# A mixer and a mixture of experts on one core: the opening of the mixer rearranged, and the residual folded into the expert sum

## The chip, the core and the metric

The kernel is one program on one core of a Trainium2 chip. The core has a matrix engine (TensorE, PE in the profile), three engines for elementwise work (VectorE or DVE, ScalarE or ACT, GpSimd or POOL), a queue engine (SyncE or SP), and 16 DMA engines that move data between the device memory and the on-chip memory. The metric is the device time of one execution in microseconds (us); lower is better.

## The reference

The input x is 4 sequences of 512 tokens of width 512, in float32. A conditioning vector c gives six rows per sequence. Cut to what matters:

```
mod = silu(c) @ wmod -> sa, ca, ga, sb, cb, gb     # each [4, 1, 512]
ga, gb = sign * max(|.|, 0.25)                     # never near zero
h = layernorm(x) * (1 + ca) + sa
proj = (h @ W_in) * mup ; z, xBC, dt = split(proj) # mup: one factor per column
xBC = silu(causal conv of 4 taps); state-space scan over 64 heads -> y
g = y * silu(z); g = g * rsqrt(mean(g^2) + eps) * norm_w
x = x + ga * (g @ W_out)                           # called x2 below
h = layernorm(x) * (1 + cb) + sb
x = x + gb * MoE(h)                                # 32 experts, top 4, inner width 256
```

## The kernel before, in words

The kernel has two functions, `mixer` (L167) and `experts` (L1251).

**The mixer** works on 16 chunks of 128 tokens; two chunks are a unit. All five engines follow one order that is written out as steps n (`ALL_STEPS`, from -16), eight steps for a chunk, sixteen for a unit. In a step, `ahead_at` names the work done ahead for the next unit (transposes of h, the projection tiles "ch" and "z" in pairs, dt, its sums "cum" and "cumT", the transposes "turn"), and `chunk_at` the work on the present chunk. Each engine runs through the steps in its own loop and in order; semaphores join them. Steps -16 to -1 have no present chunk: they prepare unit 0. From step 0 on, every step has two matrix products on PE that make the decay arguments (`arg(n + 2)`, L490), a ReLU and an exponential on ACT (L759, L764), a mask product M on DVE (L1179) and the eight heads' products on PE (`heads(n)`, L506). M has three buffers.

The opening of the mixer before: ACT issues eight small loads first and then applies SiLU to c (L655). One of the loads takes the factors mup as single elements into columns. PE makes the rows for sa and ca (`mod_rows(range(2))`, L617), DVE copies them (`mod_row`), PE turns them into columns. The columns of W_in that make z are loaded, multiplied on DVE with their factors (`scale_z`, L986, steps -14 and -13), stored in a device tensor zw_d, and all z tiles of all units load from there. The other four rows are made on PE at the end of step -9 and worked up on DVE in steps -8 and -7 (L930 to L940); in step -6 DVE builds tables (`tables`, L993 and L999) and SP stores the four rows in a device tensor mod_d; at step -5 SP loads W_out and the broadcast rows (`mod_load`, L369). In steps 0 to 3 DVE multiplies the eight slices of W_out by half the norm weight (`scale_out`, L1005).

The layout of banks, ACT's ring of tanh tiles and the weight ring of three tiles come from `plan_banks`, `plan_tanh` and `plan_weights`. SP's weight loads wait until the tile that used the buffer has been computed.

At the end of each chunk c, DVE makes x2 (`residual_sum`, L1164 and L1168) and its statistics, POOL the reciprocal deviation (`norm2`, L867 and L868), DVE the normalised rows (L1210), and POOL the affine part h2 (L871, L872). SP stores x2 in a device tensor x2_d (L455) and h2 in h2_d (L458).

**The experts** function has a routing block (which token goes to which expert), the expert loop, and a last block. In the routing block SP clears two device tensors acc_d[0] and acc_d[1] (L1378), each as large as the result. In the expert loop POOL gathers 128 rows a slot, PE multiplies them with the expert's weights (L1673, L1689) and POOL adds the result rows to acc_d[0] or acc_d[1] in turn (L1631). Behind the last weight load SP loads gb and all of x2 (xr). The last block loads both sums for the four sequences (ya on SP, L1788; yb on ACT, L1794), and DVE computes in halves of 128x1024: ya + yb (L1811), times gb (L1814), plus xr (L1818); ACT stores each half (L1798).

Of the kernel before, what the change touches and what calls it, by code (L numbers as in the profile page):

```python
# [7 lines left out]
F32 = mybir.dt.float32  # L8
# [8 lines left out]
P = 128  # L17
BATCH, SEQ, HID = 4, 512, 512
KH = HID // P
DI = 1024  # L20
# [146 lines left out]
def mixer(nc, x, cT, wmod, w_in, w_out, convp, vecs, mup, nw, dcol, gwT,  # L167
          mod_d, cum_d, zw_d, x2_d, h2_d, bank, ident, upto, ones, tv, ti):
# [4 lines left out]
    with ExitStack() as ctx:  # L173
# [3 lines left out]
        def sem(name):  # L177
# [7 lines left out]
        mupc = sb("mupc", [P, NCH])  # L185
# [35 lines left out]
        x2 = sb("x2", [P, HID])  # L221
        h2 = sb("h2", [P, HID])
# [16 lines left out]
        mod_at = {j: (slice(32 * (j % 2 if j < 2 else j - 2), 32 * (j % 2 if j < 2 else j - 2) + BATCH), int(j > 1))  # L239
                  for j in range(6)}  # L240
# [5 lines left out]
        wm += [zs[0][:, :, :].rearrange("p (k a) t -> p k (a t)", k=KH)]  # L246
        zw = [x_t[0][:, :, :].rearrange("p q (a n) -> p (q a) n", n=HID),
              xdt[0][:, :, :].rearrange("p (k h) c -> p k (h c)", k=KH)]
        mupz = ecx
# [7 lines left out]
        s_mupc = sem("s_mupc")  # L257
        s_cvp = sem("s_cvp")
# [6 lines left out]
        s_mupz = sem("s_mupz")  # L265
        s_zw = [sem(f"s_zw{i}") for i in range(2)]
        s_zscaled = sem("s_zscaled")
        s_zw_d = sem("s_zw_d")
# [48 lines left out]
        s_x2b = sem("s_x2b")  # L317
        s_sx = sem("s_sx")
# [30 lines left out]
        with nc.Block() as block:  # L349
            @block.sync  # L350
            def _(sp):
                def weight_load(i):
# [14 lines left out]
                def mod_load(b):  # L367
                    for j, dst in ((2, ga_b), (4, cb_b), (3, sb_b)):
# [39 lines left out]
                for i in range(2):  # L408
                    sp.dma_start(zw[i], w_in[:, :, i * HID:(i + 1) * HID]).then_inc(s_zw[i], 16)
                weight_load(2)  # L410
                for j in range(2, 6):
                    sp.dma_start(wm[j], wmod[j]).then_inc(s_wm[j], 16)

                pending = 3
                for n in ALL_STEPS:
                    c, a = divmod(n, NG)
                    u, s = divmod(n, STEPS)
                    if n in (-14, -13):
                        sp.wait_ge(s_zscaled, 2 * (n + 15))
                        for k in range(2):  # L420
                            sp.dma_start(zw_d[2 * (n + 14) + k], zw[n + 14][:, :, k * UT:(k + 1) * UT]).then_inc(s_zw_d, 16)
                    if n == -6:
                        sp.wait_ge(s_row, 1)
                        for j in range(2, 6):
                            rows, i = mod_at[j]
# [1434 lines left out]
```

## Time and profile before

| what | value |
|---|---|
| time, median of 3 runs | 1376.32 us (1373.14 to 1380.41) |
| time of the profiled execution | 1379.3 us |
| its span, first to last instruction | 1377.6 us |
| mean granted TensorE clock, share of full | 0.924 |
| PE busy | 1187.6 us, 86% of the span |
| DVE busy | 878.1 us, 64% |
| ACT busy | 606.7 us, 44% |
| POOL busy | 442.8 us, 32% |
| DMA traffic | 216.17 MB, mean 157 GB/s |

The mixer runs from 0 to about 784 us, the routing block to about 831 us, the expert loop to about 1338 us and the last block to the end. A busy share over the whole span mixes these four, so the rows below are of single stretches.

### The profile page before, as it was taken

The page shows a single profiled execution, that of the slowest core. Times are in us where ns is not written, and L with a number is a line of the kernel's source. Part 1 is how long each engine was busy: PE and PEld are TensorE (multiplying, and loading weights), DVE is VectorE, ACT ScalarE, POOL GpSimd, SP SyncE. Part 2 cuts the span into 40 slices and gives each one's busy share as a digit, 9 for nine tenths or more (in the row PEclk, how much of TensorE's full clock was granted, in tenths as well). Part 3 has the DMA queues.
Part 4 walks back from the last instruction along what each step waited for, and adds up shares of the span by engine and source line. Part 5 has one row for each costly group of instructions (what it writes and reads, how often), then busy time and mean ns, then how long its engine had stood idle before and what let it go on. Part 6 is the DMA issues. An engine that isn't in the chain of part 4 may idle for free. (4 is left out here: it accounts for less than half of the span.)

```text
span 1377.6 us, 21044 instructions
## 1 busy us (share of the span) xinstructions
PE 1187.6 (86%) x6582; PEld 719.4 (52%) x6582; DVE 878.1 (64%) x1645; ACT 606.7 (44%) x1289; POOL 442.8 (32%) x408
## 2 busy tenths in 40 slices
PE   4679999989999989999897447999999999999950
PEld 2456566665666656666564234444444444444420
DVE  3768868698687885977866483444444444444427
ACT  1346666756668565776565122222222222222210
POOL 3021222332314224142143222444444444444420
PEclk8879999999999999999997657999999999999985
DMA  9452222332224223232210297968897998955558
GB/s 334 141 187 64 63 80 86 110 90 61 85 86 126 70 76 89 87 96 68 77 51 26 93 350 303 321 144 229 275 342 217 330 282 242 280 94 91 95 107 329
DMA packets 97249, 216.17 MB, mean 157 GB/s; under 512 B 18912, under 2 KB 43744, under 8 KB 92144
## 3 DMA queue, kind: packets, MB, share of 16 engines
q1 hardware_dynamic: 71696, 159.59, 33.9%
q0 software_dynamic: 18848, 46.02, 15.6%
q10 hardware_dynamic: 6592, 9.13, 1.9%
q8 instruction: 61, 1.00, 0.3%
q14 instruction: 52, 0.43, 0.1%
HBM read 168.26 MB, written 46.45 MB: 156 GB/s over the span
## 5 line engine op out<-in xcount | busy, mean ns | idle before, releaser
L1673 PE MATMUL bank<-wr,xT 128*128 x672 | 303.0, 593 | 0.2 <-issue 0.2
L528 PE MATMUL bank<-hT,wring 128*128 128x256 f32 x1152 | 285.3, 400 | 13.7 <-DVE sq L1150 5.5
L528 PEld LDWEIGHTS bank<-hT,wring 128*128 128x128 f32 x1152 | 223.2, 200 | 55.8 <-issue 14.9
L1673 PEld LDWEIGHTS bank<-wr,xT 128*128 128x128 f32 x672 | 127.8, 191 | 160.4 <-issue 160.4
L1631 POOL DMA_INDIRECT acc_d<-yo,idx x82 | 130.1, 1587 | 242.2 <-DVE yo L1762 242.2
L1740 DVE TENSOR_TENSOR gu<-bank,br 128x512 f32<-128x512 f32 x84 | 58.1, 691 | 219.5 <-PE bank L1673 219.5
L1179 DVE TENSOR_TENSOR M<-M,cbm 128x1024 f32<-128x1024 f32 x128 | 165.7, 1294 | 36.4 <-ACT M L764 35.3
L759 ACT ACTIVATE M<-bank 128x512 f32<-128x512 f32 x256 | 139.1, 600 | 105.2 <-PE bank L490 105.2
L1722 ACT ACTIVATE at<-bank 128x256 f32<-128x256 f32 x83 | 31.8, 383 | 337.9 <-PE bank L1680 337.9
L1689 PE MATMUL bank<-wr,at 128*128 x328 | 154.3, 593 | 0.0
L764 ACT ACTIVATE M<-M 128x512 f32<-128x512 f32 x256 | 148.5, 641 | 0.0
L598 PE MATMUL bank<-wout,yg 128*128 128x512 f32 x256 | 119.0, 608 | 0.0
L506 PE MATMUL bank<-M,xdt 128*32 128x128 f32 x2048 | 87.2, 291 | 28.4 <-DVE M L1179 28.0
L1624 POOL DMA_INDIRECT xg<-h_d,idx x88 | 87.3, 992 | 66.1 <-POOLq L1344 27.4
L1058 DVE SCALAR_TENSOR_TENSOR cv<-pre,cvp,cv 128x256 f32<-128x256 f32 x240 | 98.3, 477 | 5.3 <-ACT cv L705 5.2
L863 POOL TENSOR_TENSOR rms<-ss,mhalf 128x1 f32<-128x1 f32 x16 | 18.7, 1171 | 212.8 <-DVE ss L1111 212.8
L506 PEld LDWEIGHTS bank<-M,xdt 128*32 128x32 f32 x2048 | 50.7, 113 | 60.6 <-issue 36.9
L1689 PEld LDWEIGHTS bank<-wr,at 128*128 128x128 f32 x328 | 55.9, 191 | 39.2 <-issue 39.2
L598 PEld LDWEIGHTS bank<-wout,yg 128*128 128x128 f32 x256 | 46.4, 191 | 52.6 <-issue 52.3
L871 POOL TENSOR_TENSOR h<-h,cb_b 128x512 f32<-128x512 f32 x16 | 25.1, 1570 | 127.2 <-DVE h L1210 127.2
L702 ACT ACTIVATE pre<-bank 128x512 f32<-128x512 f32 x40 | 23.9, 598 | 95.3 <-DVE BC L1071 45.6
L490 PE MATMUL bank<-mv,st 15*128 15x512 bf16 x256 | 53.6, 393 | 9.5 <-ACT M L759 6.8
(238 smaller groups left out, 1629.5 us busy)
## 6 DMA issues: line engine op xcount, KB each, us to landing
wr<-in_wexp SPq DMA_DIRECT2D x32, 1536.0 KB, 9.3
wring<-in_w_in SPq DMA_DIRECT2D x40, 512.0 KB, 4.5
wring<-zw_d SPq DMA_DIRECT2D x32, 512.0 KB, 3.6
br<-in_bexp SPq DMA_DIRECT2D x32, 512.0 KB, 10.6
acc_d<-zero SPq DMA_DIRECT2D x2, 4352.0 KB, 19.0
x_in<-in_x SPq DMA_DIRECT2D x8, 512.0 KB, 5.0
x<-in_x SPq DMA_DIRECT2D x16, 256.0 KB, 4.5
x_d<-x SPq DMA_DIRECT2D x16, 256.0 KB, 4.6
```

The costliest lines, as they stand in the source:

```text
L506: last = nc.tensor.matmul(t[32 * pair:32 * (pair + 1), :], rows[:, col:col + 2 * HD], M[n % 3][:, i * P:(i + 1) * P], start=(odd == 0), st ...
L528: last = nc.tensor.matmul(t[:, side * UT:(side + 1) * UT], w[:, k, side * P:(side + 1) * P], hT[:, k, :], start=(k == 0), stop=(k == KH - 1))
L598: last = nc.tensor.matmul(t[:, :], yg[:, u % 2, k, :], wout[:, k, :], start=(k == 0), stop=(k == 7))
L759: nc.scalar.activation(M[m % 3][:, i * 512:(i + 1) * 512], bank[i][:, :], ACT.Relu, scale=-1.0).then_inc(s_neg, 1)
L764: nc.scalar.activation(now, now, ACT.Exp, scale=-1.0).then_inc(s_exp, 1)
L1058: ins = nc.vector.scalar_tensor_tensor(out=cv[i % 3][:, side, :], in0=pre[tile[2]][:, side, tap:tap + UT], scalar=cvp[:, c, tap:tap + 1], ...
L1179: nc.vector.tensor_tensor(heads, heads, cbm[c % 2][:, :].rearrange("p (o t) -> p o t", o=1) .broadcast_to([P, GRP, P]), ALU.mult).then_inc ...
L1624: pool.indirect_dma_start(xg[s % 4][:, :], None, h2_d, rows(s)).then_inc(gathered[s % 4], 16)
L1631: pool.indirect_dma_start(acc_d[s % 2], rows(s), yo[s % 4][:, :], None, compute_op=ALU.add).then_inc(scattered[s % 2], 16)
L1673: product = nc.tensor.matmul(GUB[c][:, :], xT[c][:, k * P:(k + 1) * P], part(wr, rings[u + LAG], k * 2 * FF, 2 * FF), start=(k == 0), stop ...
L1689: product = nc.tensor.matmul(YB[c][:, :], at[c][:, k * P:(k + 1) * P], part(wr, rings[u], GU + k * HID, HID), start=(k == 0), stop=(k == 1))
L1740: nc.vector.tensor_tensor(gu[c][:, :], GUB[c][:, :], part(br, rings[u + LAG], 0, 2 * FF), ALU.add).then_inc(gu_read, 1)
```

## The change

The diff has two parts.

**In the mixer's opening**, z is no longer pre-scaled. The z tiles load W_in as it is; tanh takes the factor as a scale per partition, `halfz`, in two operations of half the tile; the sum of squares weighs its terms with the squared factors (`sqw` in place of ones); W_out's slices are multiplied with norm weight times half the factor, on ACT, one in each of the steps -2 to 5. The tensor zw_d with its two stores, two loads and four DVE operations goes. The factors come in as 18 rows of 128 and are transposed by one PE instruction. ACT issues two loads in all ahead of SiLU's wait besides the vector row, and the other four loads after it. The loads of wmod 2 to 5 move from the opening list into steps -13 to -10, one each; the PE rows 2 to 5 move from the end of step -9 to the end of step -1; their DVE work moves from steps -8 and -7 to steps 0 (row 2), 1 (rows 3 and 4) and 2 (row 5); their store on SP moves from step -6 to step 4, the broadcast loads from -5 to 5; W_out's load goes from -5 to -6; `tables` goes ahead of the step loop.

**For the residual**, DVE makes one more row, 1/gb (a reciprocal of 4x512), stored as a seventh part of mod_d and loaded broadcast into `rg_b`. In every chunk POOL multiplies x2 with it (x2g, 128x512) between L868 and L871, and SP stores x2g straight into acc_d[0] in place of x2 into x2_d. The routing block clears only acc_d[1] and the spare rows of acc_d[0]. The last block has (ya + yb) times gb and nothing more; xr and its four loads go.

```diff
@@ SP
-                        src = zw_d[tile[2]]
+                        src = w_in[:, :, tile[2] * UT:(tile[2] + 1) * UT]
...
-                    for j, dst in ((2, ga_b), (4, cb_b), (3, sb_b)):
+                    for j, dst in ((2, ga_b), (4, cb_b), (3, sb_b), (6, rg_b)):
...
-                for i in range(2):
-                    sp.dma_start(zw[i], w_in[:, :, i * HID:(i + 1) * HID]).then_inc(s_zw[i], 16)
                 weight_load(2)
-                for j in range(2, 6):
-                    sp.dma_start(wm[j], wmod[j]).then_inc(s_wm[j], 16)
...
-                    if n in (-14, -13):
-                        sp.wait_ge(s_zscaled, 2 * (n + 15))
-                        for k in range(2):
-                            sp.dma_start(zw_d[2 * (n + 14) + k], zw[n + 14][:, :, k * UT:(k + 1) * UT]).then_inc(s_zw_d, 16)
+                    if -13 <= n <= -10:
+                        if n == -10:
+                            sp.wait_ge(s_mod, 2)
+                        sp.dma_start(wm[n + 15], wmod[n + 15]).then_inc(s_wm[n + 15], 16)
                     if n == -6:
+                        sp.dma_start(wout[:, :, :], w_out).then_inc(s_wo, 16)
+                    if n == 4:
                         sp.wait_ge(s_row, 1)
...
-                    if n == -5:
-                        sp.wait_ge(s_rows, 64)
-                        sp.dma_start(wout[:, :, :], w_out).then_inc(s_wo, 16)
+                        sp.dma_start(mod_d[:, 6 * HID:], x2[mod_at[5][0], :]).then_inc(s_rows, 16)
+                    if n == 5:
+                        sp.wait_ge(s_rows, 80)
                         mod_load(0)
                         residual(0)
...
-                        sp.wait_ge(s_x2b, c)
-                        sp.dma_start(x2_d[(c - 1) * P:c * P, :], x2[:, :]).then_inc(s_sx, 16)
+                        sp.wait_ge(s_x2g, c)
+                        sp.dma_start(acc_d[0][(c - 1) * P:c * P, :], x2g[:, :]).then_inc(s_sx, 16)
@@ PE
+                pe.wait_ge(s_const, 5)
+                pe.wait_ge(s_mupc, 16)
+                nc.tensor.transpose(bank[1][:, 0:8 + NCH], mup18[:, :], ident[0:8 + NCH, 0:8 + NCH]).then_inc(s_mupT, 1)
...
-                    if n == -9:
+                    if n == -1:
                         mod_rows(range(2, 6))
@@ ACT
+                        for side in range(2):
+                            j = 2 * tile[2] + side
+                            ins = nc.scalar.activation(half[:, side, :], t[:, side * UT:(side + 1) * UT], ACT.Tanh,
+                                                       scale=halfz[:, j:j + 1])
...
+                    if -2 <= m < 6:
+                        if m == -2:
+                            act.wait_ge(s_wo, 16)
+                            act.wait_ge(s_scaled, 3)
+                        nc.scalar.activation(wout[:, m + 2, :], wout[:, m + 2, :], ACT.Copy,
+                                             scale=nwc[:, m + 2:m + 3]).then_inc(s_wout, 1)
@@ POOL, norm2
+                    pool.wait_ge(s_x2b, c + 1)
+                    pool.wait_ge(s_bc, 64 * (c // NQ + 1))
+                    if c:
+                        pool.wait_ge(s_sx, 16 * c)
+                    nc.gpsimd.tensor_tensor(x2g[:, :], x2[:, :], rg_b[:, :], ALU.mult).then_inc(s_x2g, 1)
@@ DVE
+                            nc.vector.reciprocal(sgn, row).then_inc(s_row, 1)
...
-                    if n in (-14, -13):
-                        scale_z(n + 14)
-                    if n in (-8, -7):
-                        mod_row(2 * n + 18)
-                        mod_row(2 * n + 19)
-                    if n == -6:
-                        tables()
-                    if 0 <= n < 4:
-                        scale_out(2 * n)
-                        scale_out(2 * n + 1)
+                    if 0 <= n < 3:
+                        for j in ((2,), (3, 4), (5,))[n]:
+                            mod_row(j)
@@ routing, SP
-                    for i in range(2):
-                        sp.dma_start(acc_d[i].rearrange("(n p) d -> p n d", p=P),
+                    sp.dma_start(acc_d[0][NT * P:, :], zero[:, 0:HID]).then_inc(zeroed, 16)
+                    sp.dma_start(acc_d[1].rearrange("(n p) d -> p n d", p=P),
...
@@ last block, DVE
-                                                    gb[:, b:b + 1, :].broadcast_to([P, 2, HID]), ALU.mult).then_inc(c_scaled, 1)
-                        for i in range(2):
-                            dve.wait_ge(c_scaled, 2 * b + i + 1)
-                            nc.vector.tensor_tensor(half(ya, b, i), half(ya, b, i), xr[:, b, 2 * i:2 * i + 2, :], ALU.add).then_inc(c_done, 1)
+                                                    gb[:, b:b + 1, :].broadcast_to([P, 2, HID]), ALU.mult).then_inc(c_done, 1)
```

## Rows read from the trace of the kernel before

**Rows 1.** Windows: stretch, length, busy PE, PEld, DVE, ACT, POOL, clock, DMA share, GB/s.

```profile
400.00:600.00 200.00, 184.90 (x1396) 125.72 (x1395) 157.96 (x298) 133.33 (x268) 56.15 (x56) 0.97 0.28 81
...
824.00:828.00 4.00, 3.78 (x18) 3.62 (x19) 3.76 (x10) 2.13 (x4) 0.00 (x0) 0.50 0.05 18
1100.00:1300.00 200.00, 200.00 (x619) 99.37 (x618) 96.09 (x207) 51.00 (x138) 87.79 (x69) 1.00 0.72 187
```

**Rows 2.** Chain of waits, end of the span: start, us, what.

```profile
1351.38 2.27 DVE ya L1818 x2
```

**Rows 3.** Windows of the last block, same columns as rows 1.

```profile
1338.00:1342.00 4.00, 0.00 (x0) 0.00 (x0) 0.00 (x0) 0.00 (x0) 0.00 (x0) 0.50 0.72 200
1342.00:1366.00 24.00, 0.00 (x0) 0.00 (x0) 19.25 (x17) 0.00 (x0) 0.00 (x0) 0.50 1.05 392
1366.00:1374.00 8.00, 0.00 (x0) 0.00 (x0) 8.00 (x8) 0.00 (x0) 0.00 (x0) 0.50 0.45 170
```

**Rows 4.** Timeline of the start, PE: start, duration, operation, idle before and releaser.

```profile
13.07 1.01 PE L617 MATMUL bank<-yg,sct 128*4 128x512 f32 x1 [13.07 <-ACT sct L655]
```

**Rows 5.** DMA issues: count, KB each, median us from issue to landing.

```profile
cum_d<-parts SPq DMA_DIRECT2D x8, 96.0 KB, 2.1
...
xdt<-in_wmod SPq DMA_DIRECT2D x1, 1024.0 KB, 10.3
```

**Rows 6.** Timeline of DVE, steps before 0.

```profile
32.35 0.29 DVE L1127 TENSOR_TENSOR dt<-bank,vrow 128x128 f32<-128x128 f32 x1 [4.21 <-PE bank L537]
...
53.14 0.68 DVE L934 TENSOR_SCALAR x<-bank 4x512 f32<-4x512 f32 x1 [3.33 <-PE bank L617]
...
66.72 1.86 DVE L993 CAST head_of<-ident 32x256 bf16<-32x256 f32 x6
68.62 2.46 DVE L999 COPY mv<-M 15x4096 bf16<-15x4096 bf16 x2
...
72.63 0.42 DVE L1148 CAST parts<-bank 64x256 bf16<-64x256 f32 x1
```

**Rows 7.** Timeline of PE, steps before 0.

```profile
49.51 0.59 PE L617 MATMUL bank<-zs,sct 128*4 128x512 f32 x1
...
73.55 3.78 PE L528 MATMUL bank<-hT,wring 128*128 128x256 f32 x8 [5.51 <-DVE sq L1150]
...
88.11 0.39 PE L490 MATMUL bank<-mv,st 15*128 15x512 bf16 x2 [2.46 <-DMA st<-cum_d]
```

**Rows 8.** Timeline of SP's queue, steps before 0.

```profile
75.46 0.51 SPq L374 DMA_DIRECT2D cum_d<-parts  x1
80.92 1.29 SPq L381 DMA_DIRECT2D px<-cum_d  x3
```

**Rows 9.** Timeline of PE, steps 0 to 3.

```profile
96.40 0.39 PE L490 MATMUL bank<-mv,st 15*128 15x512 bf16 x2
...
105.08 1.08 PE L506 MATMUL bank<-M,xdt 128*32 128x128 f32 x16 [0.33 <-DVE M L1179]
```

**Rows 10.** Groups of DVE instructions by form: busy us, mean ns, idle before.

```profile
L1179 DVE TENSOR_TENSOR M<-M,cbm 128x1024 f32<-128x1024 f32 x128 | 165.7, 1294 | 36.4 <-ACT M L764 35.3
...
L1013 DVE RECIPROCAL soft<-soft 128x128 f32<-128x128 f32 x8 | 7.6, 953 | 0.3
```

**Rows 11.** Timeline of POOL and DVE around 751 us.

```profile
750.15 2.36 POOL L859 TENSOR_TENSOR yg<-yg,Dx 128x1024 f32<-128x1024 f32 x1
...
751.07 2.00 DVE L1168 TENSOR_TENSOR x<-x,h 128x512 f32<-128x512 f32 x1
```

**Rows 12.** Groups of POOL instructions by form.

```profile
L871 POOL TENSOR_TENSOR h<-h,cb_b 128x512 f32<-128x512 f32 x16 | 25.1, 1570 | 127.2 <-DVE h L1210 127.2
```

**Rows 13.** Timeline of POOL, last chunk.

```profile
777.07 1.26 POOL L871 TENSOR_TENSOR h<-h,cb_b 128x512 f32<-128x512 f32 x1 [0.73 <-DVE h L1210]
```

**Rows 14.** Groups of ACT instructions by form.

```profile
L788 ACT ACTIVATE Dx<-cv,dc 128x256 f32<-128x256 f32 x64 | 28.9, 504 | 6.4 <-DVE cv L1071 6.4
L711 ACT ACTIVATE th<-bank 128x512 f32<-128x512 f32 x32 | 19.2, 601 | 14.4 <-PE bank L528 14.4
```

More of the change, by code:

```diff
@@ L167, in mixer @@
 def mixer(nc, x, cT, wmod, w_in, w_out, convp, vecs, mup, nw, dcol, gwT,
-          mod_d, cum_d, zw_d, x2_d, h2_d, bank, ident, upto, ones, tv, ti):
+          mod_d, cum_d, acc_d, h2_d, bank, ident, upto, ones, tv, ti):
     place, tanhs, weights = plan_banks(), plan_tanh(), plan_weights()
@@ L184, in mixer @@
         cvp = sb("cvp", [P, NCH, TAPS + 1])
[L185 removed]
+        mup18 = sb("mup18", [8 + NCH, P])
+        mupc = sb("mupc", [P, 8 + NCH])
+        halfz = sb("halfz", [P, 8])
+        sqw = sb("sqw", [P, 8, 32])
         nwc = sb("nwc", [P, 8])
@@ L221, in mixer @@
         x2 = sb("x2", [P, HID])
+        rg_b = sb("rg_b", [P, HID])
+        x2g = sb("x2g", [P, HID])
         h2 = sb("h2", [P, HID])
@@ L238, in mixer @@
         h2T = soft
-        mod_at = {j: (slice(32 * (j % 2 if j < 2 else j - 2), 32 * (j % 2 if j < 2 else j - 2) + BATCH), int(j > 1))
-                  for j in range(6)}
+        mod_at = {0: (slice(0, BATCH), sb_b, 0), 1: (slice(32, 32 + BATCH), sb_b, 0)}
+        mod_at.update({j: (slice(32 * (j - 2), 32 * (j - 2) + BATCH), h2, 3) for j in range(2, 6)})
         wm = [yg[:, :, :, :].rearrange("p i (k a) t -> p (i k) (a t)", a=4)]
@@ L257, in mixer @@
         s_mupc = sem("s_mupc")
+        s_mupd = sem("s_mupd")
+        s_mupT = sem("s_mupT")
+        s_cols_in = sem("s_cols_in")
         s_cvp = sem("s_cvp")
@@ L264, in mixer @@
         s_wdt = sem("s_wdt")
[L265 to L268, printed above, removed]
         s_wo = sem("s_wo")
@@ L435, in _ @@
                     while pending < len(weights) and weights[pending - TRIO] in closes(n):
-                        if weights[pending][0] == "zpair" and pending < STEPS:
-                            sp.wait_ge(s_zw_d, 64)
                         weight_load(pending)
@@ L615, in mod_rows @@
                         for j in js:
-                            rows, i = mod_at[j]
+                            rows, tile, i = mod_at[j]
                             last = nc.tensor.matmul(bank[i][rows, :], sct[:, k, :], wm[j][:, k, :], start=(k == 0),
@@ L624, in _ @@
                 pe.wait_ge(s_row2, 2)
-                pe.wait_ge(s_const, 5)
                 for j in range(2):
-                    rows, i = mod_at[j]
+                    rows, tile, i = mod_at[j]
                     for k in range(KH):
-                        last = nc.tensor.transpose(bank[2 + j][:, 4 * k:4 * k + 4],
-                                                   wout[rows, i, P * k:P * (k + 1)], ident[rows, rows])
+                        last = nc.tensor.transpose(bank[2 + j][:, 4 * k:4 * k + 4], tile[rows, P * k:P * (k + 1)],
+                                                   ident[rows, rows])
                 last.then_inc(s_modT, 1)
@@ L710, in leave @@
                         t = filled(act, tile)
-                        nc.scalar.activation(half[:, :, :].rearrange("p i t -> p (i t)"), t[:, :], ACT.Tanh,
-                                             scale=0.5).then_inc(s_th, 1)
+                        for side in range(2):
+                            j = 2 * tile[2] + side
+                            ins = nc.scalar.activation(half[:, side, :], t[:, side * UT:(side + 1) * UT], ACT.Tanh,
+                                                       scale=halfz[:, j:j + 1])
+                        ins.then_inc(s_th, 1)
                     elif kind == "turn":
                         p = name[2]
-                        if u == 0 and p:
-                            act.wait_ge(s_zw_d, 64)
                         if u >= 2:
@@ L925, in mod_row @@
                 def mod_row(j):
-                    rows, i = mod_at[j]
-                    row, t, sgn = wout[rows, i, :], bank[i][rows, :], x2[rows, :]
+                    rows, tile, i = mod_at[j]
+                    row, t, sgn = tile[rows, :], bank[i][rows, :], x2[rows, :]
                     dve.wait_ge(s_mod, j + 1)
```

91 lines of the change are left out of this document (36 added, 55 removed).

## The prediction

> **What bounds the kernel now.** I read the windows first, because the busy shares of the whole span mix four parts. In the middle of the mixer PE is busy for 184.9 of 200 us and in the expert loop for 200 of 200 [rows 1]. So in the loop nothing that the change takes from DMA or DVE is worth anything, and in the middle of the mixer PE can lose but hardly gain. The routing block ends on DVE's index arithmetic at 831 us, and the DMA engines have already fallen to a share of 0.05 at 824 [rows 1]; half of the clearing of acc_d can go without moving that end. That leaves the two ends of the program. The chain of waits, followed back from the last instruction, is an unbroken row of DVE operations on ya, 2.27 us for two [rows 2]. The windows of the last block show a second limit close beneath it: the DMA engines run at a share of 1.05 and 392 GB/s from 1342 to 1366 us [rows 3]. At the opening the timelines of DVE, PE and SP have to be read side by side; from 49 to 77 us DVE has work that nobody downstream is waiting for, and the work they do wait for stands behind it.
>
> **The last block.** Eight additions of xr go, 1.14 us each: 9.1 us of the DVE chain [rows 2]. The DMA engines must still bring 8.39 MB of sums and take away 4.19 MB of results, 12.58 MB. By 1366 us they had moved 4 x 0.200 + 24 x 0.392 = 10.21 MB, and in the eight us after it only 1.36 MB, because they waited for DVE's last halves [rows 3]. Without that wait the other 2.37 MB take 6.0 us at 392 GB/s, to 1372.0; with 0.9 us for the last completion the span ends at 1372.9 and not 1377.6, **4.7 us less**. DVE is not in the way then: the loads are complete at 1338 + 4 + 7.59 MB / 0.392 = 1361.4 us, and four operations of a batch end at 1366. The bounds are 3 us (stores start only behind the yb loads on ACT's queue, with gaps) and 9.1 us (the traffic hides).
>
> **The loads and stores between.** xr's 4.19 MB came under the expert loop, where PE never waited: 0. x2g's store to acc_d[0] is as large as x2's was: 0. The missing 4.2 MB of clearing: 0, as said. The gb loads stay.
>
> **The opening, what it gains.** (a) ACT starts SiLU after three load issues instead of eight, so PE's first products no longer wait for ACT until 13.07 us [rows 4]. They then wait for the second part of wmod, issued at 2.2 us and landing 10.3 us later at 12.5 [rows 5], a little earlier without the scattered load of the factors beside it. Bounds 0.5 and 3 us; I take 1.5, as that queue loses traffic too. (b) Between 49.8 and 72.63 us DVE has, in its order: 3.33 us of waiting for PE's rows 2 to 5 [rows 6]; row 2, five operations of 0.68 (0.70 from one to the next), 3.5; row 3, 0.7; row 4, 0.7; row 5, 3.5; tables, 1.86 and 2.46 us [rows 6]. All of it stands ahead of the first `parts` copy at 72.63 [rows 6], from which the decay arguments come. It sums to 16.1 us. Some 0.8 comes back, since DVE would now reach the fourth pair of projection tiles before ACT has left it. With (a) the copy comes 16.8 us earlier. `tables` now runs in the stretch where DVE multiplied z's columns (4.7 us, gone) and still had 4.21 us to spare before 32.35 [rows 6], so it costs nothing there. (c) The store of `parts`, issued at 75.46, held its reader back until 80.92 [rows 8], 5.5 us against a median of 2.1 for the eight of them [rows 5], since W_out's 2 MB were in front of it. W_out is now loaded some 12 us ahead of it. But PE's z tiles, which start at 73.55 behind DVE [rows 7], lead by 16.8 us only, and PE lost just 2.46 us at 88.11 to that load [rows 7]. So I take 2.0 of it. The first decay argument, at 88.11, comes **18.8 us earlier**. Bounds 12 and 21.
>
> **The opening, what it gives back.** The block of rows 2 to 5 is not gone: it now stands in steps -1 to 2. In the time of the old trace: PE makes argument 2 at 96.40 [rows 9]; now the rows' products stand ahead of it, 3.6 us (49.51 to 53.1 [rows 7]), so DVE can begin row 2 at 100.0. It reached this point at 93 and waits; behind it in its queue are M(1), M(2) and M(3), and PE's heads wait for those. DVE then does row 2 (3.5), M(1) (1.2), the gating of z (0.7), rows 3 and 4 (1.4), M(2) (1.2), row 5 (3.5) with its reciprocal, and M(3) (1.2). The trace has a reciprocal of 128 columns, 0.953 us [rows 10]; this one has 512 on four partitions. Bounds are 0.7, if it costs what other operations of 512 columns do, and 3.8 in proportion; I take 3.8, since a reciprocal of 128 columns already costs more than a plain operation of 512. The sum is 16.5, so M(3) is ready at 116.5. Before, PE started the heads of step 3 at 105.08, also straight behind DVE [rows 9]. That is **11.4 us later**. After that step PE has its state products and new projection tiles and runs without a wait, so the delay stays. The scaling of W_out, eight operations, leaves DVE in the same steps; it was in the old 105.08 already. On ACT it finds room, which idles in these steps. Opening in all: 18.8 - 11.4 = **7.4 us earlier**. SP waits at step 4 for DVE's row 5, but its next weight load waits for a later PE tile anyway; mod_load lands well ahead of step 12.
>
> **The steady mixer.** Tanh of z becomes two operations of 256 columns. Such a one takes 0.504 us against 0.601 for 512 [rows 14], so it costs at most 0.4 us x 32 = 13 us of ACT, which is busy for 133 of 200 us [rows 1] and ahead of PE; between 0 and 6 us of time, I take 0. POOL gets x2g, 128x512, 1.26 us as L871 takes when alone [rows 13]. POOL idles 127.2 us over 16 chunks in exactly this place [rows 12], 8 us a chunk, so POOL has room. DVE is the question: at 750.15 POOL multiplied for 2.36 us, and DVE's addition, issued at 751.07, took 2.00 us instead of the 0.69 of a free one [rows 11]; it ran when POOL was done. So x2g takes 1.26 us from DVE too. The Trainium skill (SBUF — State Buffer, "Who interferes with whom") says the two engines hold a shared port pair exclusively, and that an operation of DVE with two SBUF inputs is blocked in full by a GpSimd operation that reads SBUF; by this rule, with the row's 1.26 us and all of it passed on, the sixteen would cost 20 us. In this case's trace the 2.00 us agree. Whether PE feels it depends on M's lead. In the middle of the mixer M comes 2 to 3 us ahead of its use; I charge a tenth of 15 x 1.26, 1.8 us. In the last chunk nothing hides it: POOL had only 0.73 us before L871 [rows 13], x2g and DVE's L1210 go one after the other, and h2 comes 1.2 us later. **3.0 us lost**; bounds 1 and 20.
>
> **Sum.** 1379.3 (the profiled execution, with span 1377.6) - 7.4 - 4.7 + 3.0 = 1370.2. It lay 0.2% above the median of the runs, so the same 9.1 us from 1376.3 give **1367.2 us**.
>
> **Rivals.**
> - *Rows 2 to 5 cost nothing in their new place.* For it: ACT runs ahead there, and PE's clock is low anyway. Against it: three M's stand behind them in DVE's order, and M has only three buffers. Then the opening keeps 18.8: 1376.3 - 18.8 - 4.7 + 3.0 = 1355.8.
> - *The opening nets nothing*: the rows cost as much as they gain, because DVE's operations in steps 0 to 3 also meet POOL's, or the lead is only 12. Then only the last block is left: 1376.3 - 4.7 + 3.0 = 1374.6.
> - *The last block is DVE's alone*: the transfers hide, all 9.1 us come: 1362.8. Against it is the share of 1.05 [rows 3].
> - *x2g holds DVE, and PE follows, in every chunk* (slower). Place: steps 5 of each chunk, M behind x2g. Price 16 x 1.26 = 20.2: 1376.3 - 7.4 - 4.7 + 20.2 = 1384.4. It decides from the point where PE takes on more than 12 of these 20 us. For it: DVE is busy for 158 of 200 us and blocked in full [rows 1, 11]. Against it: M's lead of over 1.26 us in mid-mixer.
> - *The diff doesn't do what it says*, for instance a wait moved with the loads that keeps z's tiles late. I see none: z's loads have only the buffer's wait.
>
> **How the numbers follow.** Forecast 0.47; rows free 0.13; opening nothing 0.20; last block in full 0.12; x2g held throughout 0.08. A measurement of this kernel can tell about 0.5%, 7 us, from no change: faster means below 1369.4. Of the forecast's own range (1361 to 1372) some three quarters lie below it, 0.36; with rows free and last block in full, 0.61, and 0.01 of the third. Within 0.5%: 0.11 of the forecast, 0.18 of the third, 0.01 of the x2g case, 0.30. Slower: 0.08. The range takes in the first two rivals: 1355 to 1376.
>
> **What would show it.** Right: the first L490 at 69 to 70 us; a DVE stretch with row 5 and a reciprocal of 3 to 4 us, and PE's heads of step 3 at about 97 us behind M; the last block 35 us from its first load to the end, with DVE waiting for loads between its batches; the routing block as long as before. Wrong: steps 3 to 120 of the mixer longer by more than 6 us (x2g), a reciprocal under 1 us or the heads of step 3 before 90 (rows free), the DMA share in the last block below 0.9.

## The result and the profile after

The changed kernel takes **1368.64 us** (median of 5 runs, 1368.04 to 1371.74) against 1376.32 for the kernel before, a ratio of 0.9935 (95% interval 0.991 to 0.996; the ratio is not the quotient of the two medians, which is 0.9944). The forecast was 1367.2. The profiled execution took 1368.04 us, with a span of 1366.3: 11.3 less than the 1377.6 before. The execution profiled before lay 3.0 above its median and this one 0.6 below, so the traces differ by more than the medians, which differ by 7.7. Timed once more, the changed kernel gave 1369.56 us and 0.9943 (0.9925 to 0.9962).

The page of the changed kernel, busy time and DMA traffic. Before, PE had 1187.6 us, POOL 442.8 and the DMA engines 216.17 MB.

```profile
PE 1182.3 (87%) x6583; PEld 715.7 (52%) x6583; DVE 869.8 (64%) x1629; ACT 618.4 (45%) x1329; POOL 466.0 (34%) x424
...
DMA packets 101380, 204.12 MB, mean 149 GB/s; under 512 B 17517, under 2 KB 56703, under 8 KB 96275
```

The opening, timeline of PE (start, duration, operation, idle time before and what ended it). The lines answer to [rows 4, 7, 9].

```profile
12.25 1.01 PE L617 MATMUL bank<-yg,sct 128*4 128x512 f32 x1 [7.55 <-DMA xdt<-in_wmod]
...
69.60 0.39 PE L486 MATMUL bank<-mv,st 15*128 15x512 bf16 x2 [0.51 <-DMA st<-cum_d]
69.92 3.72 PE L526 MATMUL bank<-hT,wring 128*128 128x256 f32 x16
...
79.75 0.39 PE L486 MATMUL bank<-mv,st 15*128 15x512 bf16 x2
...
86.57 1.08 PE L504 MATMUL bank<-M,xdt 128*32 128x128 f32 x16 [4.51 <-DVE M L1183]
...
89.86 1.08 PE L504 MATMUL bank<-M,xdt 128*32 128x128 f32 x16 [1.67 <-DVE M L1183]
...
97.86 1.08 PE L504 MATMUL bank<-M,xdt 128*32 128x128 f32 x16 [6.39 <-DVE M L1183]
98.88 3.78 PE L581 MATMUL bank<-x_t,B_t 128*128 128x512 f32 x4
```

DVE in the same stretch [rows 6]: the copy of `parts`, then the block of rows 2 to 5 in its new place.

```profile
56.15 0.41 DVE L1152 CAST parts<-bank 64x256 bf16<-64x256 f32 x1
...
79.84 0.68 DVE L944 TENSOR_SCALAR x<-bank 4x512 f32<-4x512 f32 x1 [5.84 <-PE bank L617]
...
82.96 2.30 DVE L950 SCALAR_TENSOR_TENSOR h<-x,h 4x512 f32<-4x512 f32 x1
85.29 1.23 DVE L1183 TENSOR_TENSOR M<-M,cbm 128x1024 f32<-128x1024 f32 x1
...
93.21 3.35 DVE L954 RECIPROCAL x<-h 4x512 f32<-4x512 f32 x1
96.58 1.23 DVE L1183 TENSOR_TENSOR M<-M,cbm 128x1024 f32<-128x1024 f32 x1
```

SP's queue [rows 8]: the store of `parts` and the load that waits for it, now 2.1 us apart.

```profile
58.13 0.51 SPq L376 DMA_DIRECT2D cum_d<-parts  x1
60.25 1.28 SPq L383 DMA_DIRECT2D px<-cum_d  x3
```

The end of the last chunk, DVE and then POOL [rows 12, 13].

```profile
766.36 0.75 DVE L1168 SCALAR_TENSOR_TENSOR h<-bank,rms,ga_b 128x512 f32<-128x512 f32 x1 [0.72 <-POOL rms L868]
...
769.85 1.41 DVE L1207 TENSOR_SCALAR h<-x,mv,rs 128x512 f32<-128x512 f32 x1 [0.46 <-POOL rs L873]
777.95 0.19 DVE L1124 TENSOR_TENSOR lg<-bank,vrow 128x32 f32<-128x32 f32 x1 [6.70 <-PE bank L608]
```

```profile
769.71 1.26 POOL L878 TENSOR_TENSOR x2g<-x,rg_b 128x512 f32<-128x512 f32 x1
771.33 1.26 POOL L881 TENSOR_TENSOR h<-h,cb_b 128x512 f32<-128x512 f32 x1 [0.36 <-DVE h L1207]
```

The last block, windows with the columns of [rows 3], and the chain of waits [rows 2].

```profile
1335.00:1359.00 24.00, 0.00 (x0) 0.00 (x0) 17.12 (x15) 0.00 (x0) 0.00 (x0) 0.50 1.04 390
1359.00:1364.00 5.00, 0.00 (x0) 0.00 (x0) 1.41 (x2) 0.00 (x0) 0.00 (x0) 0.50 1.05 408
```

```profile
1332.90 22.86 DMA yb<-acc_d
...
1355.78 2.36 DVE ya L1800 x2
1358.14 1.14 DVE ya L1803
```

Where the 11.3 us of the two spans come from, read at landmarks that both traces have (one trace of each kernel; *lg* are the logits of the router, the last result of the mixer):

| landmark | before | after | gained so far | of it here |
|---|---|---|---|---|
| first decay argument on PE | 88.11 | 69.60 | 18.5 | 18.5 |
| heads of step 3 | 105.08 | 97.86 | 7.2 | -11.3 |
| x2 of the last chunk on DVE (L1164, L1168) | 772.96 | 766.36 | 6.6 | -0.6 |
| last lg on DVE | 783.68 | 777.95 | 5.7 | -0.9 |
| first expert transpose on PE | 839.49 | 833.11 | 6.4 | +0.7 |
| first load of the last block | 1337.92 | 1331.28 | 6.6 | +0.3 |
| end of the span | 1377.6 | 1366.3 | 11.3 | +4.7 |

### The profile page after: what moved, and what is told of

It reads as the page before. It is cut to its first block and busy times, and to the rows that moved or that the text cites. A ratio compares the mean times of both kernels' runs of the same rounds, so it can differ in the third digit from the quotient of the medians.

```text
span 1366.3 us, 21082 instructions
## 1 busy us (share of the span) xinstructions
PE 1182.3 (87%) x6583; PEld 715.7 (52%) x6583; DVE 869.8 (64%) x1629; ACT 618.4 (45%) x1329; POOL 466.0 (34%) x424
## 5 line engine op out<-in xcount | busy, mean ns | idle before, releaser
L526 PE MATMUL bank<-hT,wring 128*128 128x256 f32 x1152 | 279.4, 394 | 8.3 <-ACT cv L706 5.7
L526 PEld LDWEIGHTS bank<-hT,wring 128*128 128x128 f32 x1152 | 219.6, 197 | 47.6 <-issue 11.1
L1062 DVE SCALAR_TENSOR_TENSOR cv<-pre,cvp,cv 128x256 f32<-128x256 f32 x240 | 102.8, 496 | 4.9 <-ACT cv L706 4.7
L868 POOL TENSOR_TENSOR rms<-ss,mhalf 128x1 f32<-128x1 f32 x16 | 18.8, 1172 | 214.2 <-DVE ss L1115 214.2
L881 POOL TENSOR_TENSOR h<-h,cb_b 128x512 f32<-128x512 f32 x16 | 28.6, 1789 | 112.1 <-DVE h L1207 112.1
L1753 DVE SCALAR_TENSOR_TENSOR yo<-br,wv,bank 128x512 f32<-128x512 f32 x82 | 61.0, 744 | 0.6 <-issue 0.3
```

The source lines that it names most:

```text
L526: last = nc.tensor.matmul(t[:, side * UT:(side + 1) * UT], w[:, k, side * P:(side + 1) * P], hT[:, k, :], start=(k == 0), stop=(k == KH - 1))
L1062: ins = nc.vector.scalar_tensor_tensor(out=cv[i % 3][:, side, :], in0=pre[tile[2]][:, side, tap:tap + UT], scalar=cvp[:, c, tap:tap + 1], ...
L1753: nc.vector.scalar_tensor_tensor(out=yo[s % 4][:, :], in0=part(br, rings[u], 2 * FF, HID), scalar=wv[s % 4][:, 0:1], in1=YB[c][:, :], op0= ...
```

## The experiments

A ratio is always to the kernel before, timed in the same rounds, whose medians were 1377.48 (experiments 1, 4 and the first half of 3), 1378.68 (the second half of 3, and 6) and 1378.47 us (2 and the timed runs of 5). Three runs were executed once only: the single operation of experiment 4 and the first pair of 5.

**1. Rows 2 to 5 back ahead of the decay arguments.** What the opening gives back should be DVE's work on these rows in front of M(1) to M(3).

```diff
@@ PE
-                    if n == -1:
+                    if n == -8:
                         mod_rows(range(2, 6))
@@ DVE
-                    if 0 <= n < 3:
-                        for j in ((2,), (3, 4), (5,))[n]:
+                    if -3 <= n < 0:
+                        for j in ((2,), (3, 4), (5,))[n + 3]:
                             mod_row(j)
...
+                    if n == 0:
+                        nc.vector.reciprocal(...).then_inc(s_row, 1)
```

> The changed kernel with the work on rows 2 to 5 moved off the M's: PE makes them at the end of step -8 instead of -1, DVE works up row 2 in step -3, rows 3 and 4 in -2, row 5 in -1, and the reciprocal alone stays behind M(0), in step 0. Same work, same loads. Theory (the block stands ahead of M(1) to M(3) in DVE's order and gives back some 11 of the 18 us gained): PE's heads of step 3, at 97.9 us in the changed kernel, come at 85 to 88, and the whole time falls by 10 to 12 us, to about 1358. Rival (the rows cost nothing where they are; steps 0 to 3 are paced by ACT, by POOL's products or by the low clock): heads of step 3 at 95 or later, the time within 2 us of 1368.6.

Measured: 1357.47 us, ratio 0.9859 (0.9833 to 0.9886). PE's timeline of this kernel:

```profile
67.61 0.39 PE L486 MATMUL bank<-mv,st 15*128 15x512 bf16 x2 [0.48 <-DMA st<-cum_d]
...
81.19 1.00 PE L486 MATMUL bank<-mv,st 15*128 15x512 bf16 x2 [3.09 <-ACT M L759]
...
84.75 1.08 PE L504 MATMUL bank<-M,xdt 128*32 128x128 f32 x16
```

The heads of step 3 start 13.1 us earlier than at 97.86, and the median falls by 11.2. 2.0 of the 13.1 lie ahead of the first argument (67.61 and not 69.60); the other 11.1 are the stretch from there to the heads, which takes 17.14 us here, 28.26 in the changed kernel and 16.97 before. DVE no longer ends PE's longest wait there; ACT's ReLU does. So the 11.3 given back were the rows' place, not their work: DVE does the same operations (row 2 from 59.51 on), most of them where it used to idle, and all but the reciprocal ahead of the M's.

**2. The reciprocal alone, one step later.**

```diff
@@ DVE, mod_row
-                        if j == 5:
-                            nc.vector.reciprocal(sgn, row).then_inc(s_row, 1)
@@ DVE, steps
+                    if n == 3:
+                        nc.vector.reciprocal(...).then_inc(s_row, 1)
```

> The changed kernel with the reciprocal of 1/gb alone moved from behind row 5 in step 2 to step 3, behind M(4); everything else stays. Theory (M(3) stands behind the reciprocal in DVE's order and PE's heads of step 3 wait for it): heads of step 3 start 3.2 to 3.4 us earlier, near 94.5 and not 97.86; DVE has the 3.35 us in its idle 2.0 us behind M(4) and in front of the state copies, so PE keeps them: time 2.5 to 3.4 us under the changed kernel. Rival (the reciprocal only moves in front of the next M or of the state copies, and the step behind gives it back): heads of step 3 at 94.5 but those of step 4 (106.64) less than 1.5 us earlier, time within 1.5 us.

Measured: 1367.27 us, 0.9916 (0.9891 to 0.9941), 2.3 under the changed kernel's 1369.56; the two intervals overlap. The trace decides what happens in the opening. The distance between the last two groups of heads was 8.00 us (89.86 to 97.86) and is now 4.62, so 3.38 less; those of step 4 follow at 103.61, 8.33 behind and not 8.78. DVE ran the reciprocal behind M(3) and, unlike the expectation put it, still ahead of M(4), where it cost nothing. The profiled execution took 1370.69 us all the same, the slowest of the four: its middle of the mixer was longer (experiment 5), so that single time says nothing on the reciprocal.

```profile
90.66 1.08 PE L504 MATMUL bank<-M,xdt 128*32 128x128 f32 x16 [1.67 <-DVE M L1181]
...
95.28 1.08 PE L504 MATMUL bank<-M,xdt 128*32 128x128 f32 x16 [3.01 <-DVE M L1181]
...
103.61 0.64 PE L504 MATMUL bank<-M,xdt 128*32 128x128 f32 x16
```

**3. Where the lead comes from: one part of it alone.** In the kernel before, only the tables move ahead.

```diff
@@ DVE (the kernel before)
+                    if n == -13:
+                        tables()
-                    if n == -6:
-                        tables()
```

> The kernel before with one part of the change alone: DVE builds its tables behind scale_z in step -13, where it idled 4.2 us, instead of in step -6. Theory (everything DVE does before the first copy of parts delays the first decay argument one for one): the copy of parts comes 4.4 us earlier, the first argument 3 to 4.4 (the store of parts may still be held by W_out's load), and the time falls by 3 to 4 us, to about 1373. Rival (PE or the loads pace these steps): the first argument stays at 88 us, the time is the same.

Measured: 1379.99 us, 1.0016 (1.0 to 1.0031). The expectation missed and the rival held. The copy of `parts` did come 6.0 us earlier (66.61), but the first argument only 1.7 (86.44), and the state products behind step 3 at 105.94 against 106.09. SP's queue shows why, first in this kernel, then in the kernel before.

```profile
66.14 0.36 SPq L429 DMA_DIRECT2D wout<-in_w_out  x1
...
69.44 0.51 SPq L374 DMA_DIRECT2D cum_d<-parts  x1
79.31 1.28 SPq L381 DMA_DIRECT2D px<-cum_d  x3
```

```profile
67.75 0.36 SPq L429 DMA_DIRECT2D wout<-in_w_out  x1
```

The store and the load that waits for it are 9.9 us apart, with W_out's 2 MB, three broadcast loads and x in front; before it was 5.5 [rows 8]. From the issue of W_out's load to that waiting load it is 13.17 us in both (66.14 to 79.31, 67.75 to 80.92), although the store was issued 3.3 us behind W_out in one and 7.7 us in the other. So the store's completion followed the bulk loads and not its own issue, and the 1.6 us that the load gained are those by which W_out was issued earlier. The next kernel moves the bulk loads behind the store.

```diff
@@ SP (the kernel above)
-                    if n == -5:
-                        sp.wait_ge(s_rows, 64)
-                        sp.dma_start(wout[:, :, :], w_out).then_inc(s_wo, 16)
-                        mod_load(0)
-                        residual(0)
...
+                    if n == -4:
+                        sp.wait_ge(s_rows, 64)
+                        sp.dma_start(wout[:, :, :], w_out).then_inc(s_wo, 16)
+                        mod_load(0)
+                        residual(0)
```

> The kernel before with the tables built at step -13 (as in the earlier run of the tables alone) and the load of W_out, the broadcasts and the load of x moved behind the store and the first loads of the decay rows. Theory (the lead of the earlier tables was lost because the 96 KB store of parts stood in the queue with W_out's 2 MB, 9.9 us instead of 2.1): the rows' loads are issued 2 to 3 us behind the store, near 72; the first decay argument comes behind the z tiles at 79 to 81 (86.44 with the tables alone, 88.11 before); PE's heads of step 3 at 98 to 100 (104.92 and 105.08); time 5 to 6.5 us under the kernel before. Rival (PE's low clock and the two engines' work on W_out's slices set the pace in steps 0 to 3, whatever the queue does): first argument at 80, heads of step 3 at 103 or later, time within 2 us of the kernel before.

Measured: 1373.18 us, 0.9964 (0.9947 to 0.9982), 5.5 us of medians, inside the theory's 5 to 6.5.

```profile
72.01 0.51 SPq L374 DMA_DIRECT2D cum_d<-parts  x1
74.17 1.97 SPq L381 DMA_DIRECT2D px<-cum_d  x3
```

The two are 2.2 us apart. The first argument stands at 81.55 (expected 79 to 81), the last of the four groups of heads at 98.66, and the state products at 99.67, 6.4 us before those of the kernel before. DVE's 4.3 us of tables are thus worth time only if the bulk loads no longer stand in front of the store. The change did both. What moving the loads alone would give was not run; in the kernel before PE waited 2.46 us for them [rows 7], so the two parts of the 5.5 us are not told apart.

**4. The last block.** From each side, one operation less. First the kernel before without the addition of xr (the residual is left out of the result; xr is still loaded):

```diff
-                                                    gb[:, b:b + 1, :].broadcast_to([P, 2, HID]), ALU.mult).then_inc(c_scaled, 1)
-                        for i in range(2):
-                            dve.wait_ge(c_scaled, 2 * b + i + 1)
-                            nc.vector.tensor_tensor(half(ya, b, i), half(ya, b, i), xr[:, b, 2 * i:2 * i + 2, :], ALU.add).then_inc(c_done, 1)
+                                                    gb[:, b:b + 1, :].broadcast_to([P, 2, HID]), ALU.mult).then_inc(c_done, 1)
```

> The kernel before without the eight additions of xr in the last block (the sum leaves out the residual; xr is still loaded). Theory (transfers bound the last block just under DVE): from the first load of ya to the end of the span 35.0 us instead of 39.7, so 4.7 us less. Rival (DVE alone bounds it): 9.1 us less, 30.6.

Measured: 1372.18 us, 0.9968 (0.9954 to 0.9983); from the first load (1335.22) to the end of the span (1370.1) 34.9 us, against 39.7 before and 35.0 in the changed kernel. Then the changed kernel without the multiplication by gb (left out), so that DVE has one operation for each half:

```diff
-                            ... half(ya, b, i), half(yb, b, i), ALU.add).then_inc(c_sum, 1)
-                        for i in range(2):
-                            dve.wait_ge(c_sum, 2 * b + i + 1)
-                            nc.vector.tensor_tensor(half(ya, b, i), half(ya, b, i),
-                                                    gb[:, b:b + 1, :].broadcast_to([P, 2, HID]), ALU.mult).then_inc(c_done, 1)
+                            ... half(ya, b, i), half(yb, b, i), ALU.add).then_inc(c_done, 1)
```

> The changed kernel without the multiplication by gb in the last block (left out of the result): one DVE operation a half instead of two. Theory (the transfers bound the block): 35.0 us from the first load to the end as with two, within 0.5. Rival (DVE's chain still counts, since the last stores wait for it): 2.3 us less, after the last batch, or 4.5 with the batches before it too.

Measured: 1369.45 us in one run; 34.8 us from first load (1332.93) to end (1367.7). DVE now idles between the batches, and the block is 0.2 us shorter. Its timeline in this kernel, and its window (columns of [rows 3]):

```profile
1341.68 2.36 DVE L1800 TENSOR_TENSOR ya<-ya,yb 128x1024 f32<-128x1024 f32 x2 [17.87 <-DMA yb<-acc_d]
1347.04 2.36 DVE L1800 TENSOR_TENSOR ya<-ya,yb 128x1024 f32<-128x1024 f32 x2 [2.99 <-DMA yb<-acc_d]
```

```profile
1337.00:1361.00 24.00, 0.00 (x0) 0.00 (x0) 9.45 (x8) 0.00 (x0) 0.00 (x0) 0.50 1.04 391
```

Three operations a half: DVE ends the block. Two or one: the 12.58 MB at about 390 GB/s do.

**5. x2g, taken away and doubled.** Without it SP stores x2 itself, so the residual is not divided by gb and the result is another:

```diff
-                        sp.wait_ge(s_x2g, c)
-                        sp.dma_start(acc_d[0][(c - 1) * P:c * P, :], x2g[:, :]).then_inc(s_sx, 16)
+                        sp.wait_ge(s_x2b, c)
+                        sp.dma_start(acc_d[0][(c - 1) * P:c * P, :], x2[:, :]).then_inc(s_sx, 16)
@@ POOL, norm2
-                    nc.gpsimd.tensor_tensor(x2g[:, :], x2[:, :], rg_b[:, :], ALU.mult).then_inc(s_x2g, 1)
```

> The changed kernel without x2g; SP stores x2 itself in acc_d[0], so the residual enters the sum without being divided by gb (that part of the computation is changed). Theory (x2g costs PE about 0.6 us in mid-mixer and 0.9 us in the last chunk): DVE's last normalised row (L1207) takes 0.55 us and not 1.41; from DVE's x2 of the last chunk (L1168) to the last lg product it is 10.7 to 10.9 us and not 11.6; the whole mixer ends 1.0 to 2.0 us earlier than 777.95; time 1 to 2 us under the changed kernel's. Rival (x2g blocks DVE and PE follows in every chunk, sixteen times 1.26): 15 to 20 us under it. Second rival (x2g is free in mid-mixer): 0.9 us under it, all in the last chunk.

> The changed kernel without x2g (x2 itself goes into acc_d[0], not divided by gb), now timed. The one look gave 1366.23 us, span 1.8 under the changed kernel's. Theory: 1.0 to 2.5 us under the changed kernel in the same rounds, 0.9 of it in the last chunk. Rival (as with the doubled one, a wait taken from PE takes lower clock with it): 4 us or more under it.

Doubled, the same multiplication stands twice in `norm2`:

```diff
+                    link(nc.gpsimd.tensor_tensor(x2g[:, :], x2[:, :], rg_b[:, :], ALU.mult))
                     nc.gpsimd.tensor_tensor(x2g[:, :], x2[:, :], rg_b[:, :], ALU.mult).then_inc(s_x2g, 1)
```

> The changed kernel with x2g's multiplication done twice on POOL in every chunk, the second behind the first. Theory: POOL has 7 us of idle time in each chunk in that place and M is ahead of PE, so mid-mixer gives 0.5 to 3 us more; the last chunk gives 1.0 to 1.3 us, since the second multiplication stands ahead of h2. Time 1.5 to 4 us over the changed kernel's, PE's waits on M in 120 to 785 us below 31 us (28.5 in the changed kernel). Rival (DVE's blocked time reaches PE): 16 to 20 us over it.

> x2g multiplied twice in every chunk, again, now timed. In the one look it took 12.9 us more (span 1379.2 against 1366.3), 7.0 of it in mid-mixer, where the clock was at its lower level for 44.6 us in place of 28.2. Theory (DVE's blocked time makes PE wait, and each added wait brings a stretch of lower clock behind it, so the cost is real): the median is 8 to 12 us over the changed kernel in the same rounds, and PE's waits on M again near 33 us. Rival (the lower clock came by chance in that one run; what x2g's second copy costs is the 1.9 us of the last chunk and little else): 2 to 5 us over it.

And the changed kernel unaltered, beside them:

> The changed kernel itself, unaltered, once more, as the measure for the three beside it. Theory: it repeats, 1368 to 1370 us, ratio to the kernel before 0.992 to 0.995. Its trace tells how much of the mid-mixer's length is chance: from the state products at 98.88 us (L581) to those at 710.33 us it was 611.45 us, with the clock at its lower level for 28.2 us in sum (kernel before: 611.90 and 34.3); if these stretches come by chance, the sum moves by 3 us or more from run to run and the length by half of that.

| | none | one | two |
|---|---|---|---|
| time, one execution | 1366.23 | 1368.04 | 1380.91 |
| time, median of 6, 6 and 12 | 1368.05 | 1369.56 | 1378.85 |
| ratio | 0.9937 (0.9915 to 0.9958) | 0.9943 (0.9925 to 0.9962) | 1.0004 (0.999 to 1.0017) |
| x2 of the last chunk to last lg | 10.72 | 11.59 | 12.58 |
| mid-mixer, two traces each | 612.4, 609.6 | 611.5, 612.3 | 618.4, 618.9 |
| of it with the clock at 1.2 GHz | 34.6, 24.7 | 28.2, 34.3 | 44.6, 44.8 |

Mid-mixer is the stretch from the state products behind step 3 (98.88 in the changed kernel) to their last long group (710.33); in the kernel before it was 611.9 us, 34.3 of it at the lower clock. The first copy costs the last chunk 0.87 us, as it did between before and after; in the rest of the mixer its price is less than two traces of one kernel differ by, and the 1.5 us of the medians can't be told from nothing. The second copy costs 9.3 us. It is not chance: the twelve times of the doubled kernel (1376.22 to 1381.04) all lie above the six of the changed one (1368.13 to 1371.71). By the traces 1.0 us of it is in the last chunk, some 6.8 in mid-mixer, and 1.8 to 2.8 between the two. The first expectation for it (1.5 to 4 us) missed by far: the span was 12.9 us longer; in the second pair of traces it was 10.7 (1377.1 against 1366.4). PE's waits of 120 to 765 us, the changed kernel and then the doubled one (us in total, times, longest):

```profile
PE bank L504 <- DVE M L1183: 28.5, 19, 3.3
```

```profile
PE bank L504 <- DVE M L1184: 33.6, 22, 3.5
```

M comes late 22 times instead of 19, 5.1 us in all, and it does so in both doubled traces; without x2g it was 27.9 and 28.0 us, 19 times. Other waits shrink in return. All of PE's idle time in mid-mixer (its length less PE's busy time) rises from 44.4 and 42.7 to 45.3 and 45.4 us, while its busy time rises from 567.1 and 569.6 to 573.1 and 573.5. So of the 6.8 us some 1.8 are idle time and some 5.0 the same products done more slowly. The last row of the table is summed from windows of 4 us (one minus the granted clock, twice, times the length). A stretch of it, the changed kernel and the first doubled one, at the same place of the work, which both traces reach behind a wait of PE for DVE's x2 (columns of [rows 1]):

```profile
411.00:421.00 10.00, 9.18 (x74) 7.08 (x75) 9.69 (x21) 7.37 (x16) 2.09 (x3) 1.00 0.26 70
```

```profile
414.00:424.00 10.00, 9.11 (x47) 6.83 (x48) 9.79 (x19) 6.34 (x14) 3.40 (x4) 0.66 0.09 22
```

PE is as busy in both but issues 47 products instead of 74. Its wait ahead of this stretch is the same in both, 1.90 and 1.91 us (to 411.82 and 414.89), so here the low clock came without an added wait. Half of the 10 to 16 us more at the lower clock is 5 to 8 us (an estimate: at half the clock a busy PE does half the work), about what the busy time grew by. The two doubled traces have most of these stretches in the same places. What makes the clock fall more often there, the added waits for M or something else about the second copy, no run here separates. Nor is a long mid-mixer the doubled kernel's alone: with one copy, the trace of experiment 2 has 40.9 us at the lower clock and 615.5 in all, that of experiment 1 39.3 and 613.9.

**6. A better version.** The early rows of experiment 1, and in the last chunk alone x2g behind the two operations of h2, its store behind that of h2 (the store's edit is not shown).

```diff
@@ POOL, norm2 (the kernel of experiment 1)
+                    if c < CHUNKS - 1:
                         nc.gpsimd.tensor_tensor(x2g[:, :], x2[:, :], rg_b[:, :], ALU.mult).then_inc(s_x2g, 1)
...
                     nc.gpsimd.tensor_tensor(h2[:, :], h2[:, :], sb_b[:, :], ALU.add).then_inc(s_h2, 1)
+                    if c == CHUNKS - 1:
+                        nc.gpsimd.tensor_tensor(x2g[:, :], x2[:, :], rg_b[:, :], ALU.mult).then_inc(s_x2g, 1)
```

> The changed kernel with rows 2 to 5 in steps -8 to -1 (as in the run of the early rows) and, in the last chunk alone, x2g multiplied behind the two operations of h2 and stored behind h2. Theory (in the last chunk x2g and DVE's normalised row go one after the other, 0.9 us): the last lg product comes 0.8 to 1.0 us earlier than with the early rows alone (765.2 against 766.16), the time about 0.9 us under it, near 1356.6, ratio to the kernel before 0.985. Rival (the store of x2g, now the last of the mixer, is waited for by the first gather or by the clearing): the routing block gives the 0.9 us back and no time is won.

Measured: **1356.63 us**, 0.984 (0.9815 to 0.9865), the fastest of all. x2 to last lg takes 10.72 us and not 11.58, and the first expert transpose follows at 821.93 (822.35 with the early rows alone). The last lg itself stands at 765.95 against 766.16 and not at the expected 765.2, since this trace's x2 came 0.65 us later (755.23 against 754.58). The mechanism is seen in the trace; the 0.8 us between the two medians are below what the timing tells.

## Why the prediction was right, step by step

**Sum.** Forecast 9.1 us less, measured 7.7 and, timed again, 8.9. The likeliest case held: both large terms, the opening (7.4; measured 7.2) and the last block (4.7; measured 4.7). That the total fits so well is in part luck. Between the two traces 11.3 us went, and the medians fell by 2.4 to 3.6 less; x2g, charged with some 2 us too much, made up for most of that.

**The opening's lead: 18.8 forecast, 18.5 measured.** (a) was mis-sized: 1.5 forecast, 0.8 measured at PE's first product (13.07 to 12.25). As said, PE then waits for wmod, but its load got hardly faster. Nor does this 0.8 reach the projections: their first products start at 25.97 against 25.26, and DVE takes dt at 32.35 in both traces. What lead DVE has at the BC copy (48.06 against 49.13) comes from the clock, which was back at 2.4 GHz earlier (0.65 and 1.00 granted in 30 to 32 and 32 to 34 us, 0.50 and 0.50 before). So (a)'s place in the sum is filled by luck. (b) held: from BC to the copy of `parts` 15.4 us went (16.1 - 0.8 = 15.3 forecast), and the copy came 16.5 us earlier (16.8). (Rows 2 and 5 take DVE 3.3 and 3.4 us each, not the 3.5 reckoned, since one of the five operations takes 0.41.) (c) held: 2.0 of the 3.4 us that the store's reader gained (5.5 to 2.1) reach PE. Experiment 3 shows what the prediction's sum hid: (b) and (c) are not independent terms. With (b)'s tables alone the lead goes into the queue. The fit to 0.3 us is better than the opening repeats: in the six traces of kernels with this same opening (the changed kernel twice, x2g left out twice, doubled twice) the first argument stands at 67.95 to 70.49, a lead of 17.6 to 20.2 over the one trace before. The Trainium skill (DMA: Bandwidth & Descriptors, "Queues, rings and completion order") says that each DMA engine takes the descriptors of a queue in the order of its ring; the 9.9, 5.5 and 2.1 us, and the 13.17 us of experiment 3, agree with it.

**What it gives back: 11.4 forecast, 11.3 measured, by two errors that cancel.** DVE began row 2 at 79.84, 1.4 us sooner than forecast (100.0 - 18.8 = 81.2), because sixteen products of the projection (L526) ran in 3.72 us at a granted clock of 1.00, where they had taken 5.41 at 0.68; and from there to M(3)'s end it took 18.0 us instead of 16.5, because two operations of row 2 took 0.94 and 2.30 us, beside POOL's products of 80.58 to 84.71, where the same ones in row 5 take 0.42 and 0.69. The reciprocal was 3.35 us (3.8 forecast, from 128 columns in proportion); experiment 2 shows that it was passed on in full. Experiment 1 shows that the rest was too, and refutes the rival that rows are free there. This size does repeat: from the first argument to the heads of step 3 all six traces take 28.26 or 28.27 us.

**The last block: 4.7 forecast, 4.7 measured.** The second limit was read off the windows' DMA share, and experiment 4 confirms it from both sides: 34.9, 35.0 and 34.8 us with three kernels. The rival of 9.1 us is refuted.

**x2g: 3.0 forecast, 0.9 to 1.5 measured.** The last chunk's term was right in kind (1.2 forecast, 0.87 measured, since DVE and POOL overlap a little). The 1.8 us for the middle were too much. The Trainium skill (SBUF — State Buffer, "Who interferes with whom") says that tensor_scalar can run in a mode that takes both of DVE's port pairs, and that DVE and GpSimd then shut each other out. L1207, such an operation, agrees in kind: it took 1.41 us beside POOL's x2g where it takes 0.55 alone. What the blocking costs is decided by cover. The first copy added 0.5 us to PE's waits for M, the second, of the same size, 5.1, and 9.3 us of time. My tenth of 15 x 1.26 was a guess at this cover: I had counted M's lead of 2 to 3 us in each chunk and not looked at the nineteen places where PE already waits for M. The slower rival (20 us, PE held in every chunk) did not come even with two copies. But a slowdown that eats the whole gain lay one multiplication away, about half of it in products at the lower clock, which no rival named.

**Loads between, routing and gathers: 0 forecast**, 0.7 and 0.3 us gained by the landmarks. No run tells these from the spread: from the last lg to the first expert transpose it is 55.8 us before and 55.2 after, and 53.6 to 56.2 in the traces of the experiments.

## What to carry to other kernels

Price moved work by what stands behind it in its engine's order, not by its length: four rows and a reciprocal cost 11.3 us ahead of three M's and 0.2 in the idle steps before (17.14 us against 16.97). A lead for a small store is worth next to nothing while bulk loads stand in front of it in its queue; look at both before you move one. When you take operations off the engine that ends a stage, first look for the limit beneath it, and when you add to an engine with cover, double the addition once to see how much cover is left.

## What was not expected of the hardware

The granted clock moves single executions by as much as several of these edits do. In one kernel's two traces (x2g left out) mid-mixer had 34.6 and 24.7 us at 1.2 GHz and took 612.4 and 609.6 us. The changed kernel has the same pair of patterns: one trace of each has a low stretch 288 to 296 us behind the start of mid-mixer (0.80 and 0.77 granted in its halves with x2g, 0.81 and 0.76 without), and in the other trace of each the clock stays up there. One such place in full: the same part, from the state products at 504.02 before and at 497.51 after, took 40.58 and 38.89 us, and all of the difference lies in its first 7.5 us, where products of the same form took 2.73 and 1.89 us. Both kernels wait 1.91 us for DVE just before; in one the clock falls behind this wait (0.83 over ten us), in the other it stays at 1.00. Two single executions can thus differ by several us without any difference in the kernels' work.

A reciprocal on DVE costs far more for a column than a plain operation: 3.35 us for 512 columns beside 0.69, with 4 partitions in use, and 0.95 for 128 [rows 10].
